# Bias and x added in DRAM for the softmax's bulk rows, and values spread over 22 steps

## The edit

The last seven bulk units (58 to 64) no longer pass through SBUF. SyncE stores the bias alone to their rows of the output, one unit in each of the score stage's last seven steps. After its last add of the score stage, GpSimd issues for each of them a DMA that adds the rows of `x` in DRAM to the rows of the output in DRAM. GpSimd waits for these before its first scatter. In the last stage the 29 pairs of V are spread by `v_to` over 22 steps, one or two in each, instead of two in each of the first 14 steps and one in the next.

```diff
-        plan.setdefault(("S", 0), []).append((u, "pool"))
+        plan.setdefault(("S", 0), []).append((u, "rows"))
...
+def v_to(q):
+
+    return min(NP, V_SM + -(-(NP - V_SM) * (q + 1) // 22)) if q >= 0 else V_SM
...
+ROWS = [u for u in range(NU) if BY[u] == "rows"]
+BUFFERED = [u for u in range(NU) if BY[u] != "rows"]
...
         def load_unit(sp, u):
-            if u < NU:
+            if u < len(BUFFERED):
...
+        def fill_rows(sp, k):
+
+            u = ROWS[k]
+            need(sp, s_acc[k % 8], 16 * (k // 8))
+            sp.dma_start(ob[:, u * BR * D:(u + 1) * BR * D].rearrange("p (r d) -> p r d", d=D),
+                         bob[:, None, :].to_broadcast([P, BR, D])).then_inc(s_fill[k % 8], 16)
+
+        def add_rows(pool, k):
+            u = ROWS[k]
+            pool.wait_ge(s_fill[k % 8], 16 * (k // 8 + 1))
+            pool.dma_start(ob[:, u * BR * D:(u + 1) * BR * D], xb[:, u * BR * D:(u + 1) * BR * D],
+                           accum_op=ALU.add).then_inc(s_acc[k % 8], 16)
...
             for q in range(NQ):
                 bulk_turns(sp, ("B", q))
+                if q >= NQ - len(ROWS):
+                    fill_rows(sp, q - NQ + len(ROWS))
...
-            bulk_turns(sp, ("S", 0))
             sp.dma_start(tailb[:, :], x[NROW * P:N, :]).then_inc(s_tail, 16)
...
-            bulk_adds(pool, nc.gpsimd, "pool", ("S", 0))
+            for u, _ in PLAN[("S", 0)]:
+                add_rows(pool, ROWS.index(u))
...
             def add_bulk_done():
                 for i in range(NB):
-                    pool.wait_ge(bst[i], 16 * len(range(i, NU, NB)))
+                    pool.wait_ge(bst[i], 16 * len(range(i, len(BUFFERED), NB)))
+                for i in range(8):
+                    need(pool, s_acc[i], 16 * len(range(i, len(ROWS), 8)))
                 pool.wait_ge(s_tail3, 16)
...
             for q in range(NQ):      # ScalarE; TensorE's loop changes alike, with values(p)
-                for p in range(V_SM + 2 * q, min(V_SM + 2 * q + 2, NP)):
+                for p in range(v_to(q - 1), v_to(q)):
                     copy_v(p)
```

More of the change, by code:

```diff
@@ L246, in gnn_program @@
             "v_in_psum", "v_ready", "weighted_v", "weighted_in_psum", "attn_scanned", "wo_in_psum", "out_rows_ready"))
-        s_sc, bo_x = sem("rows_scattered"), sem("bo_in_ring")
+        s_sc, bo_x, s_fill, s_acc = sem("rows_scattered"), sem("bo_in_ring"), sems("rows_filled", 8), sems("rows_accumulated", 8)
         bld, bst = sems("bulk_loaded", NB), sems("bulk_stored", NB)
@@ L268, in bulk_turns @@
         def bulk_turns(sp, step):
-            for u, _ in PLAN.get(step, []):
-                store_unit(sp, u)
-                load_unit(sp, u + NB - 1)
+            for u, e in PLAN.get(step, []):
+                if e != "rows":
+                    store_unit(sp, u)
+                    load_unit(sp, u + NB - 1)
+        def fill_rows(sp, k):
[8 more added lines that the diff above has]
+                           accum_op=ALU.add).then_inc(s_acc[k % 8], 16)
         def bulk_adds(eng, engine, name, step):
```

## The computation

```python
h = jnp.maximum(_layernorm(x), 0.0)
x = x + relu(segment_sum(edge_weight[:, None] * (h @ W)[src], dst))
h = jnp.maximum(_layernorm(x), 0.0)
Q, K, V = h @ Wq, h @ Wk, h @ Wv                      # 8 heads of 32
score = einsum('ehd,ehd->eh', Q[dst], K[src]) / sqrt(32)
score = score + relu(efeat @ W1 + b1) @ W2 + b2
ex = exp(score - segment_max(score, dst)[dst])
alpha = ex / segment_sum(ex, dst)[dst]
x = x + segment_sum(alpha[:, :, None] * V[src], dst) @ Wo + bo
```

## Baseline

| | before |
|---|---|
| median of 3 runs | 845.96 us |
| the profiled execution's own time | 850.64 us |
| its span | 848.8 us |
| mean granted TensorE clock | 0.913 of full speed |
| busy: TensorE / VectorE / ScalarE / GpSimd | 660.3 / 595.5 / 372.2 / 611.1 us |
| DMA: moved, mean rate | 196.20 MB, 231 GB/s |

### Profiler output for the unedited kernel

One profiled execution on the slowest core, in us unless ns is written; L12 is line 12 of the kernel. 1 busy time (PEld: TensorE's weight loads), 2 busy tenths in 40 slices (PEclk: granted clock), 3 DMA queues, 4 the chain that ended last, 5 costly groups with the idle time before them and its releaser, 6 DMA issues.

```text
span 848.8 us, 11661 instructions
## 1 busy us (share of the span) xinstructions
PE 660.3 (78%) x3638; PEld 538.2 (63%) x3638; DVE 595.5 (70%) x1483; ACT 372.2 (44%) x745; POOL 611.1 (72%) x474
## 2 busy tenths in 40 slices
PE   1567586775676919889898989899668999999960
PEld 0345354554454618768787878788557888888840
DVE  6566685778776737768777787774898666559930
ACT  0644354555554308646576657574123322322100
POOL 5777777777777148778788878785760567767885
PEclk9968998898887968999999999999879999999985
DMA  6778988888889464978989888898860966766772
GB/s 187 217 206 244 306 242 256 272 261 255 262 255 303 158 207 141 318 298 289 328 286 331 290 311 284 327 312 317 316 218 21 151 114 140 145 141 155 155 152 73
DMA packets 104090, 196.20 MB, mean 231 GB/s; under 512 B 26330, under 2 KB 75149, under 8 KB 104030
## 3 DMA queue, kind: packets, MB, share of 16 engines
q1 hardware_dynamic: 60818, 134.96, 47.8%
q0 software_dynamic: 31808, 49.13, 23.6%
q10 hardware_dynamic: 11404, 11.36, 3.9%
HBM read 133.16 MB, written 77.47 MB: 248 GB/s over the span
## 4 chain that ended last, share of the span: by engine, by line
POOL 34%; PE 24%; issue 20%; DMA 11%; DVE 8%; ACT 1%; POOLq 0%; SPq 0%; DVEq 0%; ACTq 0%
PE bank L956 21%; POOL store L428 9%; POOL bulk L278 8%; POOL x_ring L435 8%; POOL store L443 6%; DMA bulk<-in_x 4%; POOL out_x L491 3%; PE bank L960 3%; DMA store<-in_x,src_gather 2%; DMA x_rows<-x_ring 2%; DMA x_ring<-patch_rows 1%; DVE aT L753 1%; DVE stage L888 1%; DVE store L936 1%; DVE store L942 1%
## 5 line engine op out<-in xcount | busy, mean ns | idle before, releaser
L278 POOL TENSOR_TENSOR bulk<-bulk,bo_all 128x1536 f32<-128x1536 f32 x44 | 156.0, 3551 | 36.7 <-DMA bulk<-in_x 36.3
L753 DVE TENSOR_TENSOR_SCAN aT<-flags,aT,bank 128x512 f32<-128x512 bf16 (+1 forms) x96 | 115.3, 1242 | 46.8 <-PE bank L960 46.8
L491 POOL DMA_INDIRECT out_x<-store,out_scatter x98 | 101.6, 1036 | 46.4 <-issue 25.2
L435 POOL DMA_INDIRECT x_ring<-in_x,out_scatter x98 | 108.3, 1105 | 29.9 <-issue 28.7
L428 POOL DMA_INDIRECT store<-in_x,src_gather x98 | 103.6, 1057 | 35.0 <-issue 29.6
L443 POOL DMA_INDIRECT store<-x_rows,slot_gather x98 | 103.3, 1054 | 26.7 <-issue 26.0
L714 DVE BATCH_NORM_STATS2 st<-store 128x6 f32<-128x256 f32 x196 | 68.4, 411 | 74.2 <-DMA store<-in_x,src_gather 60.3
L956 PE MATMUL bank<-W_sb,aT 128*128 128x256 f32 x392 | 101.1, 403 | 16.5 <-DVE x_ring L761 16.5
L956 PE MATMUL bank<-Wq_sb,stage 128*128 128x256 f32 x392 | 96.0, 389 | 17.8 <-ACT stage L594 17.7
L960 PE MATMUL bank<-ident,stage 128*128 128x128 f32 (+2 forms) x255 | 45.0, 339 | 73.8 <-ACT stage L540 56.1
L956 PE MATMUL bank<-Wo_sb,aT 128*128 128x256 f32 x392 | 92.8, 391 | 8.4 <-DVE store L942 8.1
(11 more groups left out here) (152 smaller groups left out, 1190.2 us busy)
## 6 DMA issues: line engine op xcount, KB each, us to landing
bulk<-in_x SPq DMA_DIRECT2D x65, 768.0 KB, 6.6
out_x<-bulk SPq DMA_DIRECT2D x65, 768.0 KB, 4.3
x_rows<-x_ring SPq DMA_DIRECT2D x24, 512.0 KB, 3.4
x_ring<-x_rows POOLq DMA_DIRECT2D x24, 512.0 KB, 7.1
x_ring<-x_rows ACTq DMA_DIRECT2D x21, 512.0 KB, 6.2
flags<-cont_b SPq DMA_DIRECT2D x48, 128.0 KB, 4.8
stage<-in_src SPq DMA_DIRECT2D x24, 196.0 KB
stage<-in_eattr SPq DMA_DIRECT2D x12, 256.0 KB
```

What stands on the lines that cost most here:

```text
L278: engine.tensor_tensor(v, v, bob[:, None, :].to_broadcast([P, BR, D]), ALU.add).then_inc(badd[name], 1)
L435: pool.indirect_dma_start(xrow(t), None, x, bass.IndirectOffsetOnAxis(ap=out_i[:, t:t + 1], axis=0), bounds_check=N - 1, oob_is_err=False) ...
L491: pool.indirect_dma_start(out, bass.IndirectOffsetOnAxis(ap=out_i[:, t:t + 1], axis=0), slot(t), None, bounds_check=N - 1, oob_is_err=Fals ...
L753: ins = nc.vector.tensor_tensor_scan(aT[q % 2][:, c, 0:n], flg[q % 4][:, 0:n], bank[c][:, 0:n], first, ALU.mult, ALU.add)
```

## Timing with the edit

Run time went down by 2.9%.

| | before | after |
|---|---|---|
| median | 844.88 us (4 runs) | 822.26 us (4 runs) |
| ratio | | 0.9707 (95%: 0.9677 to 0.9736) |
| the profiled execution's own time, and its span | 850.64, 848.8 us | 819.33, 817.5 us |
| mean granted TensorE clock | 0.913 | 0.928 |

The kernel is 22.6 us faster by the medians. The two profiled executions differ by 31.3 us; 7 us of that lie in layer 0, whose code is the same in both (in the six other traces of this document it took 308.8 to 312.1 us). To see the rest, cut each trace at three rows of VectorE: its first statistics of the score stage's second half-quad (315.16 us before, 308.11 after), the end of its last reduction of scores (596.99, 591.21) and its first weighing of V (656.15, 638.15).

A forecast was written before the change was run, and what follows sets the result against it. Bounds: GpSimd's adds and DMAs until 559 us, then TensorE; VectorE in the softmax; in the last stage TensorE until 769 us and GpSimd's scatters from 798. 846 - 9 - 14 + 4 = 827 us, range 816 to 843.

The forecast's parts named there:

- GpSimd's adds slow VectorE's chain: Softmax: removing GpSimd's adds saves 3 us from two scans, 3 from copies, about 3 from tensor operations: 9 us, all on the chain.
- Even steps keep GpSimd fed: Last stage: with even steps of about 6.6 us GpSimd scatters nearly without a gap, ending at 833 instead of 848.8; 14 us counted.
- The stores of the bias cost 4 us in the score stage: Last 90 us of score stage: seven bias stores (5.4 MB) replace two loads of 1.6 MB; 4 us charged.
- The strongest way to the other side: DRAM additions at a third of plain rate land 25 to 30 us after softmax, delaying first scatter: 855 us; slower overall 0.10.
- The sum: Whole kernel: 846 - 9 - 14 + 4 = 827 us.

## Looking back

### Why the prediction was right, and which of its terms were off

The forecast was 827 us in a range of 816 to 843; 822.26 us were measured, 22.6 us under before where 19 had been forecast. The main cause is that GpSimd set the pace of two stages. In the softmax GpSimd's tensor adds held up VectorE, instruction by instruction: taking the adds away and keeping their transfers brought the softmax from 59.2 to 46.9 us, as long as in the full change, and seven GpSimd adds on idle buffers, put into the changed kernel, brought it from 46.9 to 63.7. The five traces without GpSimd's adds there have a softmax of 44.1 to 46.9 us, the three with them 59.2 to 63.7. In the last stage GpSimd, with 98 scatters to issue, first waited for TensorE's long steps (21.3 us in all) and was behind later: spreading V's products alone brought that wait to 4.8 us and the stage from 192.7 to 179.1 us.

- **GpSimd's adds slow VectorE's chain, worth 9 us.** Right in its mechanism, too small in size: 12.2 us by the trace. The term was composed of 3 us from two scans, 3 from the copies and 3 from the tensor operations. The rows give 3.2 + 3.1 for two backward scans, 3.2 for the copies, 3.1 + 3.2 for two tensor operations and 0.8 for a short one: 16.5 us before rounding. About 4 us of it were given back, since TensorE, at its own values of V in the gaps, now keeps VectorE waiting: 3.69 us in place of 1.10 before the first pass over the segments' ends, 1.81 in place of 0.64 before the last scans, and 0.7 more for ScalarE's exponential. The slip was in counting two scans and two tensor operations at about half of what their rows lose; each stalled operation lost up to one whole add of 3.4 us, short or long. The forecast had no term for what VectorE would wait for instead, and these two errors have opposite signs: that 9 came as near to 12.2 as it did is in part luck.
- **Even steps keep GpSimd fed, worth 14 us.** 13.3 us by the trace. The forecast put 165 us between the first scatter and the end (98 scatters of 1.31 us, 22 loads of 1.42, and 5 at the end); it was 167.9 (649.65 to 817.5), and 181.1 before. With V's products spread over 18 steps in place of 22 the stage took 184.8 us, in between, and GpSimd waited 11.3 us; TensorE's mean step set against GpSimd's 6.7 us per quad had given 8, without the 2.65 us before the first scatter.
- **The stores of the bias cost 4 us in the score stage.** The traces say less: the stage took 283.1 us against 281.8, although the DMA share rose to 1.03 and 1.00 in two of the last 20-us stretches, from 0.87 and 0.93. By the trace the term was about 3 us too large; by the timed runs of a kernel without these stores (ratio 0.9602, 0.9529 to 0.9676, against 0.9707, 0.9677 to 0.9736) it may have been right or too small. This term is open.
- **The strongest way to the other side, additions in DRAM that land after the softmax and hold back the scatters.** It did not come: the last of them was issued at 622.3 us, having waited 23.8 us for its bias to land, and the DMA engines were idle from 630 us, 8 us ahead of the last stage and 19 ahead of the first scatter. With them running the DMA engines moved 224 GB/s, two thirds of the 334 GB/s of plain transfers and not a third. The wait for the last bias was 11.9 us with the bulk rows alone changed and 2.2 with 18 steps, by the same code.
- **The sum.** Its two errors, 3 us each by the traces, have the same sign: the softmax brought more and the stores cost less. The stages of the traces give 24.2 us in place of 19, the medians 22.6.

The parts add up within their intervals. The bulk rows alone measured a ratio of 0.9845 (0.9785 to 0.9905), the spread products of V alone 0.9818 (0.9757 to 0.9878), and both together 0.9707 (0.9677 to 0.9736). They act in different stages, one behind the other, and neither touched the other's: the rows alone left the last stage at 190.4 us, the spreading alone left the softmax at 61.2.

### What to carry to other kernels

Bulk work given to an idle engine isn't free while another engine's chain of small operations sets the time: compare the mean of the same operation in a busy and in a quiet stretch before placing it, count up to one whole blocking instruction for each operation that meets it, and then ask what the shortened chain will wait for next (here 4 of 16.5 us went back to TensorE). Where an in-order engine has more work than time in a stage, even out the steps that feed it: most of what it idles early it is behind at the end (here 13 to 14 us of the 16 us that it waited less). A transfer that adds for you moves the work from the engines to the DMA engines, and can be placed where these have nothing to do, if the slower rate still ends before the next stage needs the result.

### What the runs showed of the hardware

- VectorE's scans and tensor operations on SBUF and GpSimd's adds excluded each other for whole instructions. A VectorE operation on 112x896 that takes 1.09 us took 4.13 to 4.26, and two scans on one row of 112 numbers took 6.81 us in place of 0.60. Copies with one input did so too (a pair of 1x104 took 3.45 and 3.53 us in place of 0.37), but not all: copies of 112x1 beside an add kept their 0.15 us, and four reads of a row from PSUM their 0.80. Transfers into and out of SBUF at the same time changed nothing (scan 2.06 us with loads and stores beside it at 358 to 366 GB/s). The Trainium skill says so in "SBUF — State Buffer", section "Who interferes with whom": a VectorE instruction with two SBUF inputs contends with a GpSimd instruction that reads SBUF, and DMA doesn't contend with the engines. The rows of the scans and the tensor operations agree with the first, and the 2.06 us beside transfers with the second.
- The additions from DRAM to DRAM were slow but steady: with them, and one bias store, running the DMA engines were full (share 1.05) at 224 GB/s, where plain traffic in the score stage made 334 GB/s at a share of 0.94. One of 768 KB landed after 15.9 us in the median, with six in flight, where a plain store of that size took 4.5, mostly in the score stage.
- A store of 768 KB from one row of 1 KB repeated landed after 9.5 us in the median, twice the time of the plain one; from 560 to 640 us it was 9.3 against 5.2. Why was not tested. The profile page's HBM writes rose by 5.5 MB (77.47 to 82.97 MB), the seven stores of the bias; its HBM reads stayed at 133.16 MB, so the additions' reads of their destination do not show there.
